# A transformer layer on eight cores: a quarter of the normalizations on GpSimd, three loads of x in flight, one of the two gate-unit copies on ScalarE, and a new order of loads around the feed-forward

## The diff under test

- The first stage: GpSimd normalizes each fourth tile of rows (`on_pool`). The loads of the tiles of x 4 to 11 wait each for the tile three before it. The weights of Q and K are issued behind the second tile, those of V behind the sixth. In the first rounds the statistics and scales stand behind the shift, the normalization and the evictions of the round.
- The gate unit: the up half is copied out of PSUM by ScalarE (`up_copy`), the gate half by VectorE as before; VectorE copied both before.
- Reciprocals: their store and their broadcast load are two entries of SyncE's order, the second at least 3 us later in the rehearsal. The last query tile's reciprocals, product and store move behind the attention stage, into the first tile of the feed-forward.
- The hand-over: single gate or up products (`gate_part`), up to four, may be put into the last steps of attention; before it was one pair ahead of the last context run. Six of the eleven weight buffers now lie in wqk, and four of them are loaded once the last projection of Q and K is done. The first context tile moves to lnx.
- The rehearsal's constants and starting state change with it, so the order of the whole second stage is found anew.

```diff
-DDELAY = 7000
-NDELAY = 13000
+DDELAY = 10000
+NDELAY = 12000
...
-        rope_end = {(w, 0, tt): (0 if tt < 3 else 4000) for w in "QK" for tt in range(NROPED)}
-        fill_end, fill_free, tanh_end, cev_end = {}, 0, {}, {}
-        self.items, self.scalar, self.vector = {}, [], []
+        rope_end = {(w, 0, tt): (0, 0, 1500, 6200)[tt] for w in "QK" for tt in range(NROPED)}
+        fill_end, fill_free, tanh_end, cev_end = {}, 2800, {}, {}
...
-        rec_end, norm_end = {}, {}
+        rec_end, norm_end, stores, back = {}, {}, [], {}
         pe = act = 0
-        dve = 4000
+        dve = 6200
...
+            if stores and max(rec_end[stores[0]] + 3000, norm_end.get(stores[0] - 1, never if stores[0] else 0)) <= now:
+                a = stores.pop(0)
+                back[a] = now
+                self.stored.setdefault(s + 1, []).append(("S", a))
+                jobs.append((ne + 6, "N", a, 0))
             if act <= now:
-                if tanhs and copied[tanhs[0]] + to_act <= now and (ne > s or copied[tanhs[0]] + LATE <= now):
+                if ups and fill_end[ups[0]] + to_act <= now and len(waiting) - (ups[0] in waiting) == 0:
+                    m = ups.pop(0)
+                    self.scalar.append(("U", m))
+                    act = now + 480
+                    up_end[m] = now + 600
+                    fill_free = max(fill_free, act + 250)
+                elif tanhs and copied[tanhs[0]] + to_act <= now and (ne > s or copied[tanhs[0]] + LATE <= now):
...
-                        jobs.append((ne + 6, "D", m, 0))
+                        if m + 1 < len(self.order):
+                            self.stored.setdefault(s + 1, []).append(("D", m))
+                            jobs.append((ne + 6, "D", m, 0))
...
-                        dve = now + {"G": 1200, "P": 1330, "V": 1200}[fk]
-                        fill_free = dve + 250
+                        dve = now + {"G": 600, "P": 1330, "V": 1200}[fk]
+                        fill_free = max(fill_free, dve + 250)
...
-                            if w == "N" and max(rec_end[a], norm_end.get(a - 1, never if a else 0)) + NDELAY > now:
+                            if w == "N" and back[a] + NDELAY > now:
                                 continue
-                            if w == "U" and tanh_end[a] + to_dve > now:
+                            if w == "U" and max(tanh_end[a], up_end[a]) + to_dve > now:
...
                                 self.stored.setdefault(s + 1, []).append(("R", a))
-                                jobs.append((ne + 8, "N", a, 0))
+                                stores.append(a)
...
-                elif fill_free <= now and not evicts:
+                elif fill_free <= now and not evicts and not ups:
...
+                elif s + 1 == n and self.parts < 4 and exp_end.get(n - 2 + self.parts // 2, never) + to_pe <= now and \
+                        (fill_free > now or evicts or taken < n or gates):
+                    pick = "g"
...
+                if pick == "g":
+                    self.items.setdefault(s, []).append("g")
+                    pe = now_ + 190 + 8 * unit
+                    self.parts += 1
...
+                        if cur == ("P", NG - 1, nIT - 1, 0):
+                            self.stored.setdefault(s + 1, []).append(("Z", m))
...
+                        if cur[0] == "G":
+                            ups.append(m)
...
-        W = [wv_s[:, i * 1024:(i + 1) * 1024] for i in range(2)] + [lnx[:, i * 1024:(i + 1) * 1024] for i in range(9)]
+        W = [wqk[:, i * 1024:(i + 1) * 1024] for i in (4, 5, 0, 1, 2, 3)] + [lnx[:, i * 1024:(i + 1) * 1024] for i in range(5)]
         wo_s = tabs
-        ctile = [wqk[:, 0:4096], Vs[1]]
+        ctile = [lnx[:, 5120:9216], Vs[1]]
...
-        bank = F + [SS[:, i * 512:(i + 1) * 512] for i in range(4)] + C
+        bank = [SS[:, i * 512:(i + 1) * 512] for i in range(4)] + F + C
...
+        def on_pool(rt):
+            return rt % 4 == 3
+
+        def wait_normed(engine, rt):
+
+            pooled = len([r for r in range(rt) if on_pool(r)])
+            if rt - pooled > 0:
+                engine.wait_ge(s_xnb, rt - pooled)
+            if pooled > 0:
+                engine.wait_ge(s_xnp, pooled)
...
-                pool.dma_start(out=wq_s[0], in_=wq_l[0]).then_inc(s_wq[0], 16)
-                pool.dma_start(out=wk_s[0], in_=wk_l[0]).then_inc(s_wk[0], 16)
                 pool.memset(epsv, 1e-5).then_inc(s_one, 1)
                 pool.memset(one, 1.0).then_inc(s_one, 1)
                 pool.wait_ge(s_x[1], 16)
+                pool.dma_start(out=wq_s[0], in_=wq_l[0]).then_inc(s_wq[0], 16)
+                pool.dma_start(out=wk_s[0], in_=wk_l[0]).then_inc(s_wk[0], 16)
+                pool.wait_ge(s_x[5], 16)
                 pool.dma_start(out=wv_s, in_=wv_l[0]).then_inc(s_wv, 16)
-                pool.wait_ge(s_xnb, nRT - 4)
+                for rt in range(nRT):
+                    if on_pool(rt):
+                        pool.wait_ge(s_nmr, rt // 2 + 1)
+                        if rt >= 4:
+                            pool.wait_ge(s_fill, tokens_done(rt - 4))
+                        pool.tensor_scalar(xnb[rt % 4], xl[rt % NX], lnsc[:, rt:rt + 1], lnbi[:, rt:rt + 1],
+                                           ALU.mult, ALU.add).then_inc(s_xnp, 1)
+                wait_normed(pool, nRT - 4)
                 pool.dma_start(out=wq_s[1], in_=wq_l[1]).then_inc(s_wq[1], 16)
                 pool.dma_start(out=wk_s[1], in_=wk_l[1]).then_inc(s_wk[1], 16)
-                pool.wait_ge(s_xnb, nRT)
+                wait_normed(pool, nRT)
...
                     if t == 0:
-                        pool.wait_ge(s_fill, 2 * NFILL)
+                        pool.wait_ge(s_hb, NGATE)
+                        for i in range(2):
+                            pool.wait_ge(s_hst[i], 16 * len(range(i, NGATE, 2)))
...
                 def load_x(rt):
                     if rt >= NX:
-                        sp.wait_ge(s_xnb, rt - NX + 1)
+                        wait_normed(sp, rt - NX + 1)
+                    elif rt >= 4:
+                        sp.wait_ge(s_x[rt - 3], 16)
...
-                def load_reciprocals(G):
+                def store_reciprocals(G):
                     sp.wait_ge(s_rec, G + 1)
                     sp.dma_start(out=rec_d[G].rearrange("h (b c) -> (h b) c", b=64, c=8), in_=drec).then_inc(s_rst, 16)
+
+                def load_reciprocals(G):
                     sp.wait_ge(s_rst, 16 * (G + 1))
                     if G > 0:
                         sp.wait_ge(s_cn, G)
                     sp.dma_start(out=rcb, in_=rec_d[G].unsqueeze(1).broadcast_to([2, 64, 512])).then_inc(s_rb, 16)
 
+                def store_context(G):
+                    g, it = plan.order[G]
+                    sp.wait_ge(s_cn, G + 1)
+                    sp.dma_start(out=ctx_d[it][:, g, :], in_=cb[G % 2]).then_inc(s_cst[G % 2], 16)
...
                         elif what == "R":
+                            store_reciprocals(k)
+                        elif what == "S":
                             load_reciprocals(k)
+                        elif what == "Z":
+                            sp.wait_ge(s_fill, 2 * k + 2)
+                            sp.wait_ge(s_conv, 16 * 6)
+                            for n in range(2, 6):
+                                load_weight(n)
                         elif what == "X":
                             sp.wait_ge(s_fill, 2 * k + 2)
                             sp.wait_ge(s_conv, 16 * NW)
-                            for n in range(2, 6):
+                            for n in range(6, 10):
                                 load_weight(n)
                         elif what == "Y":
                             for i in range(2):
                                 sp.wait_ge(s_hst[i], 16 * len(range(i, NGATE, 2)))
-                            for n in range(6, NW):
+                            for n in range(10, NW):
                                 load_weight(n)
                         else:
-                            g, it = plan.order[k]
-                            sp.wait_ge(s_cn, k + 1)
-                            sp.dma_start(out=ctx_d[it][:, g, :], in_=cb[k % 2]).then_inc(s_cst[k % 2], 16)
+                            store_context(k)
+                load_denominators(NGRP - 1)
...
+                    elif n == NW + 7:
+                        store_reciprocals(NGRP - 1)
+                    elif n == NW + 9:
+                        load_reciprocals(NGRP - 1)
+                    elif n == NW + 20:
+                        store_context(NGRP - 1)
...
-                                pe.wait_ge(s_xnb, rt + k + 1)
+                                wait_normed(pe, rt + k + 1)
...
-                    if n < 2:
+                    if n < 4:
+                        pe.wait_ge(s_exp, NSTEP - 1 + n // 2)
+                    elif n < 6:
                         pe.wait_ge(s_fev, 2 * (NFILL - NPRE))
-                    elif n < 6:
```

(111 more changed lines are left out.)

## The program it belongs to

```python
# x: (8, 4096, 1024) f32, 16 heads of 64, hidden size 3072, int32 weights / 127
xn = layernorm(x)                       # no scale, no shift, eps 1e-5
q, k, v = xn @ Wq.T + bq, xn @ Wk.T + bk, xn @ Wv.T + bv
q, k = rope(q), rope(k)
s = causal_softmax(q @ k.T / 8) @ v @ Wo.T + bo
h = silu(xn @ (w_gate/127).T) * (xn @ (w_up/127).T)
g = silu(h @ (w_down/127).T)
return x + s * g
```

## The kernel as it stood

| | |
|---|---|
| median of 3 runs | 2189.77 us |
| the profiled execution | 2193.8 us |
| its span, first to last instruction | 2192.1 us (8 cores: 2174.3 to 2192.1) |
| TensorE (PE) busy | 2124.6 us, 97% |
| ScalarE (ACT) busy | 1256.1 us, 57% |
| VectorE (DVE) busy | 1099.9 us, 50% |
| GpSimd (POOL) busy | 100.7 us, 5% |
| chain that ended last | PE 91%, DMA 4%, DVE 2% |
| DMA, mean | 108 GB/s |

### Its profile

One profiled execution on the slowest core, in us unless ns is written; L12 is line 12 of the kernel. 1 busy time (PEld: TensorE's weight loads), 2 busy tenths in 40 slices (PEclk: granted clock), 3 DMA queues, 4 the chain that ended last, 5 costly groups with the idle time before them and its releaser, 6 DMA issues.

```text
span 2192.1 us, 54738 instructions; the slowest of 8 cores (2174.3 to 2192.1 us)
## 1 busy us (share of the span) xinstructions
PE 2124.6 (97%) x20736; PEld 1020.5 (47%) x20736; DVE 1099.9 (50%) x2281; ACT 1256.1 (57%) x1442; POOL 100.7 (5%) x196
## 2 busy tenths in 40 slices
PE   4999999999999999999999999998999999999998
PEld 2644444555444455444455544433444444444443
DVE  5875575465566656566656567644123223223222
ACT  5787877878778878888877888873011010110110
POOL 0000000000000000000000000000001001000000
PEclk9999999999999999999999999999999999999999
DMA  9533133031412402212111201223876676675672
GB/s 263 139 58 67 36 61 74 25 63 45 77 41 55 81 16 62 64 33 53 48 24 33 58 24 46 63 56 119 276 250 189 210 250 184 215 249 186 213 212 91
DMA packets 137821, 236.16 MB, mean 108 GB/s; under 512 B 38752, under 2 KB 66016, under 8 KB 134752
## 3 DMA queue, kind: packets, MB, share of 16 engines
q1 hardware_dynamic: 118272, 165.04, 24.5%
q0 software_dynamic: 19296, 67.65, 13.7%
HBM read 217.16 MB, written 52.69 MB: 123 GB/s over the span
## 4 chain that ended last, share of the span: by engine, by line
PE 91%; DMA 4%; DVE 2%; issue 1%; ACT 0%; SPq 0%; DVEq 0%; ACTq 0%
PE FF L722 34%; PE CC L825 16%; PE SS L872 11%; PE FF L906 7%; PE SS L906 7%; PE SS L818 5%; PE FF L818 3%; PE CC L818 2%; PE SS L919 2%; PE CC L919 2%; PE CC L722 1%; DMA dns<-nrm 1%; DMA lnx<-wsc 1%; DMA rcu<-rec_d 1%; DMA PR<-x 1%
## 5 line engine op out<-in xcount | busy, mean ns | idle before, releaser
L973 ACT ACTIVATE PR<-SS 128x1024 bf16<-128x1024 f32 (+1 forms) x1088 | 1036.0, 997 | 238.2 <-PE SS L872 231.9
L722 PE MATMUL FF<-xnT,lnx 64*128 64x512 bf16 x4096 | 512.6, 377 | 12.7 <-DVE lnx L1090 8.1
L872 PE MATMUL SS<-QK 64*128 64x512 bf16 (+3 forms) x2304 | 380.8, 361 | 1.2 <-ACT PR L973 1.2
L722 PEld LDWEIGHTS FF<-xnT,lnx 64*128 64x128 bf16 x4096 | 208.5, 94 | 247.3 <-issue 64.1
L825 PE MATMUL CC<-PR,VT 128*32 128x512 bf16 (+3 forms) x4608 | 273.3, 361 | 0.0
L1090 DVE COPY lnx<-FF 128x512 f32<-128x512 f32 x256 | 164.8, 686 | 182.7 <-PE FF L722 182.0
L722 PE MATMUL FF<-xnT,wqk 64*128 64x512 bf16 x1824 | 230.6, 378 | 5.2 <-DVE VT L1077 2.5
L1009 ACT ACTIVATE rsc<-FF 128x512 bf16<-128x512 f32 x32 | 17.4, 594 | 379.2 <-PE FF L906 379.2
L906 PE MATMUL FF<-lnx,QK 128*128 128x512 bf16 x624 | 185.6, 379 | 3.1 <-DMA lnx<-wsc 3.1
L825 PEld LDWEIGHTS CC<-PR,VT 128*32 128x32 bf16 x4608 | 143.9, 97 | 94.4
L1211 DVE TENSOR_TENSOR PR<-SS,PR 128x512 f32<-128x512 f32 x32 | 22.0, 687 | 328.9 <-PE SS L919 328.9
(11 more groups left out here) (116 smaller groups left out, 1803.5 us busy)
## 6 DMA issues: line engine op xcount, KB each, us to landing
lnx<-wsc SPq DMA_DIRECT2D x261, 256.0 KB, 3.7
rcu<-rec_d SPq DMA_DIRECT2D x64, 256.0 KB
hid_d<-lnx SPq DMA_DIRECT2D x128, 128.0 KB, 4.5
QK<-hid_d SPq DMA_DIRECT2D x8, 2048.0 KB, 10.5
wqk<-wsc SPq DMA_DIRECT2D x59, 256.0 KB, 3.4
VT<-x POOLq DMA_DIRECT2D x22, 512.0 KB, 9.4
wsc<-wf_l POOLq DMA_DIRECT2D x40, 256.0 KB, 5.3
out<-VT POOLq DMA_DIRECT2D x40, 256.0 KB, 4.0
```

Source lines behind the costliest of these rows:

```text
L722: return pe.matmul(out, w[r], x[r], start=start, stop=stop, skip_group_check=True, tile_position=(64 * h, 0))
L872: mm = pe.matmul(Sl[s % 2][:, h * 512 + off:h * 512 + off + w], Ks[g % 2][64 * h:64 * h + 64, j * 128:(j + 1) * 128], q[64 * h:64 * h + 64 ...
L973: act.activation(P3[s % NP][:, :, 0:w], Sl3[s % 2][:, :, 0:w], AF.Exp, scale=0.125).then_inc(s_exp, 1)
```

## Forecast, written ahead of the run

TensorE was taken to bound the kernel, busy 2124.6 of 2192.1 us, so only some 67 us idle could be won. Terms of -9, -6, -2 and +2 us summed to -15 to -17 us: 2174 us, range 2160 to 2187.

## On the chip

New time over old: 0.9971, so close to no change.

| | before | after |
|---|---|---|
| median of 10 runs | 2189.55 us | 2184.52 us |
| profiled execution; its span on the slowest core | 2193.8; 2192.1 (core 7) | 2184.1; 2182.5 (core 2) |
| mean of the eight cores' spans | 2183.5 us | 2175.6 us |

The ratio of after to before is 0.9971, 95% interval 0.996 to 0.9982: faster by 0.3%, where 0.7% was forecast, and inside the range. The ratio leaves out four executions of the changed kernel in which one die ran at a lower clock; the medians do not, here and in the experiments, and without them the changed kernel's is 2182.98 us, 6.6 us less than before.

The account below looks back on a forecast made before the run.

Parts of the forecast that it names:

- The start: First stage, first 30 us: x in flight limited and weights behind x start TensorE 8 to 12 us earlier; counted -9 us.
- ScalarE's relief: First stage: ScalarE, busy 19.24 of 20 us, gives up a quarter of the 1.23 us normalizations and can follow.
- the term that I set at zero: Attention stage: TensorE has 2.25 us of idle time in 500, so nothing to gain.
- 128 copies on ScalarE: Attention stage: copies of about 0.6 us each raise ScalarE's share from 80% to about 86%; counted +2 us.
- the stall at 1400 us: Between 1400 and 1450 us: TensorE idles 4.6 us behind VectorE's denominator load; longer delay and moved last tile return -2 us.
- the step that failed: Hand-over to the feed-forward: early gate parts fill the eviction waits, weights loaded after the last projection shorten the weight wait; -6 us.
- The strongest way to the other side: Attention stage: ScalarE's up copy delays scores 128 times, 0.2 us each, 26 us, giving about 2199 us; slower had 0.09.

## Review

### Why the direction was right and the size was not

**What the time did.** The change made the kernel faster by 0.3% (2189.55 to 2184.52 us). Forecast were 15 to 17 us less, 2174 us; measured were 5.0, or 6.6 by the executions that the ratio counts. TensorE's work is the same, so the time follows its idle time, in means of the eight cores: 6.1 us less at the start (up to 125 us), 6.6 us less in the attention stage (125 to 1440 us), and 5.0 us more at the hand-over to the feed-forward (1440 to 1600 us). The forecast had counted 9 less, no change, and 6 less. The main cause of the small gain is the hand-over, and there mainly one wait: SyncE, whose queue is in order, waits 15 to 20 us on every core (17.7 us on the slowest) until a 4 KB store of reciprocals has landed, and the weights stand behind it. TensorE then waits 10.3 to 17.8 us for weights. One run moved the load that needs this store 21 weight loads back, and the product and the context's store behind it too. The store still took 24.9 us to land on the slowest core, but no weight waited for it: the idle time of the hand-over fell from 16.6 to 8.4 us and the kernel took 2173.82 us, 10.7 us less.

That this run comes out at the forecast 2174 us is luck in part. Its idle time is 6.1 us less than before at the start, 6.9 less in the attention stage and 3.2 less at the hand-over, so the forecast's misses cancel.

The rival, that the queues are simply full (309 GB/s between 1520 and 1550 us on the slowest core) and weights must be late, fell for the weights: with the same bytes, and that load moved back, TensorE's waits for them fell to between 3.0 and 6.6 us, against 3.2 to 7.6 us before the change. It keeps a part: TensorE waits 5 to 9 us for the 2 MB load of the hidden blocks on four of eight cores, and at most 1.6 us before the change.

The Trainium skill, DMA: Bandwidth & Descriptors, section "Anatomy of one DMA", says that transfer engines never wait on semaphores and the issuing sequencer does. The trace agrees: 17.7 us of SyncE's time. For transfers that GpSimd issues, the same section has a fixed cost of about 2 us. This store is SyncE's; it took 1.5 us before the change, and among the burst the same 4 KB took 20.4 us. The same page, section "Queues, rings and completion order", has the descriptors of one issuer's row consumed in ring order on each transfer engine. The store was issued at 1508.40 us, 1.5 us behind the 2 MB load and behind nine weights of 256 KB, which fits. But these are 4.25 MB at most, and at the 317 GB/s between 1508 and 1529 us some 6.5 MB moved in 20.4 us. The 5.5 MB that GpSimd issued between 1508.03 and 1512.72 us ran at the same time, and before the change they were issued 25.2 us behind the store. No run here tested the store from another issuer, or GpSimd's loads later, so how the 20.4 us divide stays open.

**The start: right in kind, wrong in its reason.** I counted -9 us from three tiles of x in flight, at 303 GB/s and weights behind x, with TensorE starting 8 to 12 us earlier, and said that ScalarE's relief lets it follow. TensorE's first matmul came 5.1 us earlier (19.4 to 14.3 us), and its idle time up to 100 us fell by 5.0 us, up to 125 us by 6.1. Undoing either, with the rest of the change in place, cost nothing: with all x at once the kernel took 2182.07 us, with the weights first as well 2181.26 us, with all normalizations on ScalarE 2181.58 us, none slower than the changed kernel's 2184.52. The order of the loads and GpSimd's share were not undone together. What carried most of the gain was a part of the change that I had not priced: the shift of tiles 0 and 1 standing ahead of the statistics of tiles 2 and 3 in VectorE's order, and so on for five rounds, with the scales on ScalarE moved likewise. Undone alone it took back 4.3 of the 5.0 us of idle time, and 3.6 of the 6.3 us by which the first score step had come earlier (the kernel took 2186.01 us); the rest is not told apart. Before, the normalization of rows that had arrived waited, in order, behind statistics of rows that had not. The chain of waits stayed one of loads of x, until 33.42 us: 190, 252 and 230 GB/s in the first three 10 us, means of the cores, not 303. The rate was taken from the one stretch where the queue was already full.

**The attention stage: the term that I set at zero.** I forecast +2 us for 128 copies on ScalarE and -2 us for the stall at 1400 us. The idle time between 125 and 1440 us fell by 6.6 us, from 8.3 to 1.7. The stall was sized well: 2.6 us less between 1380 and 1440 us. The other 4.0 us lay between 125 and 1380 us, where I had read one window of one core (2.25 us idle in 500) as the whole stage; before the change the eight cores differ there from 3.6 to 10.5 us. The copies cost nothing that shows: the 128 of them took 76.5 us, ScalarE's share rose from 80% to 83% on the slowest cores, not 86%, and with both copies back on VectorE the kernel took 2185.84 us, not less. With the last tile back in the attention stage the idle time there was 1.3 us, with the copies undone 2.4 us, so neither is the main cause. Left are, among the parts of the new order, the longer delay ahead of the reciprocals and their store and load as two entries; VectorE's 7.7 us wait for denominators, which ended at 1434.85 us on the slowest core, became 3.2 us in two. Neither was undone alone, so which part of the new order gave the 6.6 us stays open.

**The hand-over: the step that failed.** I counted -6 us from the gate parts and from weights loaded earlier, and took the last tile's move into the feed-forward for a part of the 2 us gained at 1400 us, with no wait of its own. The eviction waits did go (3.5 + 2.1 us on the slowest core before, none after). Yet the idle time from 1440 to 1600 us rose by 5.0 us, from 11.6 to 16.6. The term that I had put at nothing is SyncE's wait, 17.7 us, where the last tile's three small transfers had been put: between weight loads of an in-order queue, at the height of the burst. With that wait out of the way the idle time was 8.4 us, so the -6 us as I had meant them were worth 3.2. With the last tile back in the attention stage the kernel took 2184.8 us, no better: there VectorE waits 19.6 us for the broadcast load, SyncE 13.5 us for VectorE's product with weights behind it, and TensorE 11.5 us for VectorE and 6.1 us for weights.

**The strongest way to the other side**, stalls of exponentials behind the up copy, did not come: TensorE's waits for ScalarE's exponentials are 1.8 us in three.

**The clock.** After its wait TensorE ran at the lower level: eight matmuls took 3.48 us at 1547.60 us, where eight took 1.89 us at 1533.66 us, and the granted clock from 1500 to 1600 us is 0.925 in the mean of the cores (0.985 before). The Trainium skill, TensorE: Matmul & The Clock Gate, section "HAM oscillation", describes such waits for transfers pulling the clock down; the rows agree. So a wait costs more than its own length, by the slower work behind it. With the late load the idle time fell by 8.5 us and the mean of the spans by 9.9 us (2175.6 to 2165.7), so some 1.3 us may be that cost, an estimate from the two differences. Between the kernels before and after the change it made no difference to the result: the clock fell at other places before, and the busy time, 2123.8 us, is that of before, 2124.6 us.

### To carry to other kernels

Before a small round trip (store, then load of the same data) is moved into an in-order queue, look at what stands behind its wait and at how full the transfers are at that moment: put the dependent half as far back as its consumer allows. Test an order against the rows that have not arrived: whatever needs late data should stand behind all that needs only what is there. And read idle time in all stretches and cores of a stage, not in one.

### What the runs showed of the hardware

- A 4 KB store took 1.5 us from issue to landing where its core moved 93 GB/s (1500 to 1520 us before the change), and 20.4 us (24.9 us with the late load) behind a 2 MB load and weights, beside 5.5 MB that GpSimd had issued, at 317 GB/s.
- The clock of TensorE fell in the first 60 us only where it had begun to work early and then waited: 0.86 to 0.93 on four cores of the changed kernel (busy for 13.8 us in the first 35, mean of the eight), and 1.00 on all cores before (6.0 us) and with the first rounds' order undone (7.3 us). With all x at once, the weights first and 11.6 us of work it stayed at 1.00 too, so early work alone does not explain it. Idle time between 35 and 60 us goes with it: 4.2 to 5.4 us on the four cores whose clock fell, 0.9 to 2.7 us on the four others, and 0.9 to 2.6 us on the cores that had the weights first.
- With the late load, cores 1, 3, 5 and 7 took 2156.5 to 2161.2 us, and cores 0, 2, 4 and 6 2170.0 to 2173.6 us, with the wait for the 2 MB load on the latter. In other executions of the same kernel, too, mostly one core of each pair (0 and 1, 2 and 3, and so on) is the slower one, but not always the even one: in one of them core 0 took 2161.4 us and core 1 2168.6. Why is not known.
- GpSimd normalized a tile of 128x1024 (f32 in, bf16 out) in 1.195 us, no slower than ScalarE, whose tiles took 1.23 us.
